# A two-layer decoder on eight cores: the ends and the seam of the graph layers reordered, and the first attention's weights as four tensors in HBM

### Which function is being tuned?

```python
x = _layernorm(x + linear_attn(x, Wq, Wk, Wv, Wo))        # feature map elu + 1
x = _layernorm(x + graph_attn(ctx_512, x, W0, ..., W1, ...))
x = _layernorm(x + ternary_swiglu_ffn(x, w1, w3, w2))
x = _layernorm(x + rope_causal_attn(x, Wq, Wk, Wv, Wo))    # 16 heads of 16
x = _layernorm(x + latent_cross_attn(x, ctx_512, Wq, w_kc_q, w_kc_kv, W_qr, W_kr, Wo))
x = _layernorm(x + top2_of_8_moe(x, gate, wi_0, wi_1, wo))

def gat_layer(x, adj, W, a_self, a_neigh, b):
    feat = jnp.einsum('nf,hfo->hno', x, W)
    attn_self = jnp.einsum('hno,ho->hn', feat, a_self)
    attn_neigh = jnp.einsum('hno,ho->hn', feat, a_neigh)
    e = attn_self[:, :, None] + attn_neigh[:, None, :]
    e = jax.nn.leaky_relu(e, LRELU_ALPHA)
    e = e + MASK_VAL * (1.0 - adj)[None, :, :]
    alpha = jax.nn.softmax(e, axis=-1)
    out = jnp.einsum('hnm,hmo->hno', alpha, feat) + b[:, None, :]
    out = jnp.transpose(out, (1, 0, 2)).reshape(out.shape[1], -1)
    return jax.nn.elu(out)
```

### What was edited?

The four weight matrices of the first attention become tensors of their own in HBM; their places in SBUF stay. In stage a the node features are made tile by tile between the turns, the first two edge sums move behind the output projection, ScalarE copies features and makes slopes after the attention's copies, the mask is made for each tile as soon as that tile is normed, and the first fillers go from 10 to 12. Units are divided by VectorE and GpSimd together throughout (units 9, 10 and 12 were GpSimd's alone). ScalarE moves a turned unit before the exponent of the current unit instead of after it. The first unit of the second layer has its edge sums, slopes and maxima split into halves with a bank and semaphores of their own. Fillers around the seam and the last unit are dropped or replaced by folds; one group of folds ("c", 2) moves from stage d to stage b; the rounding parts are handed out anew, and part 6 moves into stage c.

```diff
@@ -212,18 +213,18 @@
-        FOLDS = [("b", 0), ("b", 1), ("c", 0), ("c", 1), ("e", 0), ("e", 1), ("e", 2), ("e", 3), ("k", 0), ("k", 1),
-                 ("k", 2), ("c", 2), ("c", 3), ("k", 3)]
+        FOLDS = [("b", 0), ("b", 1), ("c", 0), ("c", 1), ("c", 2), ("e", 0), ("e", 1), ("e", 2), ("e", 3), ("k", 0), ("k", 1),
+                 ("k", 2), ("c", 3), ("k", 3)]
         FOLD_SIZE = {"b": 16, "c": 8, "e": 4, "k": 4}
         FOLD_ORDER = [(f, i) for f, (product, _) in enumerate(FOLDS) for i in range(FOLD_SIZE[product])]
-        FOLD_B, FOLD_Q, FOLD_O = 2, 13, 8
-        FOLD_BANKS = (5, 7, 5, 7, 5, 7, 7, 0, 7, 0, 5, 0, 0, 5)
-        FOLD_BESIDE = [0, 0, 4, 4, 4, 0, 3, 3, 6] + [4] * 4 + [0, 4, 4]
-        FOLD_BESIDE_D = 2
-
-
-        PART, BY_GPSIMD = 2 * HP // 3, (2, 3, 4, 7, 8)
-        TERNARY_BESIDE = {(0, 10): (0,), "nodes": (2,), "rows": (1,), (1, 1): (3,), (1, 3): (4,), (1, 10): (5,), "normalised": (6,)}
+        FOLD_B, FOLD_Q, FOLD_O = 2, 13, 9
+        FOLD_BANKS = (5, 7, 5, 7, 5, 7, 5, 7, 0, 7, 0, 5, 0, 5)
+        FOLD_BESIDE = [0, 0, 4, 4, 4, 0, 3, 3, 6] + [4] * 4 + [0, 4, 0]
+        FOLD_BESIDE_D = 1
+
+
+        PART, BY_GPSIMD = 2 * HP // 3, (1, 3, 4, 7, 8)
+        TERNARY_BESIDE = {(0, 10): (0,), "nodes": (1,), "rows": (3,), (1, 1): (4,), (1, 10): (2,), "normalised": (5,)}
@@ -241,7 +242,7 @@
-        DIVIDED_BY_BOTH = (*range(GH + 1), GH + 3, *range(GH + 5, UNITS))
+        DIVIDED_BY_BOTH = tuple(range(UNITS))
@@ -249,7 +250,7 @@
-            return (early if part < 7 else ptb_flat)[:, part % 6 * PART:(part % 6 + 1) * PART]
+            return (early if part < 6 else ptb_flat)[:, part % 6 * PART:(part % 6 + 1) * PART]
@@ -260,16 +261,17 @@
-        EDGE_BANKS = (0, 1, 6)
-
-
-        KEEP_BUSY_A = (10, 1, 8)
-        KEEP_BUSY = (6, 4, 5, 11)
+        EDGE_BANKS, HALF_BANK = (0, 1, 6), 3
+
+
+        KEEP_BUSY_A = (12, 1, 8)
+        KEEP_BUSY = (5, 4, 5, 11)
         KEEP_BUSY_E = (2,)
-        KEEP_BUSY_B = [3, 4] + [1] * 3 + [0, 1, 1] + [0, 2, 1, 1] + [1, 0, 1, 2]
-
-        KEEP_BUSY_SEAM = (2, 1, 3, 7)
+        KEEP_BUSY_B = [3, 4, 2, 2, 1, 0, 1, 1] + [0, 2, 1, 1] + [1, 0, 1, 0]
+
+        KEEP_BUSY_SEAM = (3, 4)
+        LAST_C = FOLD_ORDER.index((4, 0))
         ROW_BANKS, SUM_BANKS, LOGIT_BANKS = (3, 1), (0, 3), (3, 4)
@@ -290,13 +292,13 @@
             for i, what in enumerate(("wk", "wv", "wq")):
-                load(wa[:, 2 * i * D:2 * (i + 1) * D], a["wa"][:, 2 * i * D:2 * (i + 1) * D], what)
+                load(wa[:, 2 * i * D:2 * (i + 1) * D], a["wa_" + what[1]], what)
                 if what == "wv":
...
             load(ident_block[:], a["c_ident_block"], "ident")
-            load(wa[:, 6 * D:8 * D], a["wa"][:, 6 * D:8 * D], "wo")
+            load(wa[:, 6 * D:8 * D], a["wa_o"], "wo")
             load(X[:], a["x"], "x")
@@ -407,15 +409,14 @@
                     last.then_inc(nd_ps, 1)
-                node_features(0)
                 pe.wait_ge(ld["ident"], 16)
                 for t in range(TT):
+                    node_features(0, (t,))
                     pe.wait_ge(a_tok_done, t + 1)
...
                     last.then_inc(at_ps, 1)
-                    edge_sums(t)
                 pe.wait_ge(ld["wo"], 16)
@@ -424,7 +425,7 @@
                     last.then_inc(y_ready, 1)
-                for n in range(2, GH):
+                for n in range(GH):
                     if n == 5:
@@ -459,9 +460,9 @@
-            def node_features(l):
-                ps = claim(4, (ft_done, l + 1))
-                for t in range(TT):
+            def node_features(l, tiles=range(TT)):
+                ps = claim(4, (ft_done, l + 1)) if 0 in tiles else bank[4]
+                for t in tiles:
                     nodes = slice(t * P, (t + 1) * P)
@@ -469,7 +470,8 @@
                                              start=(c == 0), stop=(c == DC - 1))
-                last.then_inc(ft_ps, 1)
+                if TT - 1 in tiles:
+                    last.then_inc(ft_ps, 1)
@@ -480,9 +482,13 @@
                     to = ps[:, s * S:(s + 1) * S]
+                    if n == GH and s == 1:
+                        to = claim(HALF_BANK, (b_lr, n + 1))[:, s * S:(s + 1) * S]
                     pe.matmul(to, sel_r[:, h, :], trow[:, :], start=True, stop=False)
...
                                      start=False, stop=True)
+                    if n == GH and s == 0:
+                        last.then_inc(b_half_z, 1)
                 last.then_inc(b_z, 1)
@@ -573,7 +579,7 @@
                     if l:
-                        keep_busy(claim(2), KEEP_BUSY_SEAM[2])
+                        keep_busy(claim(2), KEEP_BUSY_SEAM[0])
                         edge_sums(first)
@@ -593,21 +599,21 @@
                         node_rows(1, 0)
-                        keep_busy(claim(5), KEEP_BUSY_SEAM[0])
                     else:
                         nodes_back(0)
-                        keep_busy(claim(3), KEEP_BUSY_SEAM[0])
+                        fold(LAST_C - 4, LAST_C)
                     gat_mix(2 * l + 1)
...
                         fold(folds_before(GH), folds_before(GH + 1))
-                        keep_busy(claim(3), KEEP_BUSY_SEAM[1])
                         node_rows(1, 1)
                     else:
-                        keep_busy(claim(3), KEEP_BUSY_SEAM[3])
+                        keep_busy(claim(3), KEEP_BUSY_SEAM[1])
+                        fold(LAST_C, LAST_C + 4)
                         nodes_back(1)
                 weight_sums(1)
-                fold_piece(4)
+                fold(LAST_C + 4, LAST_C + 8)
                 fold_piece(5)
+                fold_piece(6)
@@ -629,7 +635,7 @@
                         turn_context()
-                    fold_piece(6 + k)
+                    fold_piece(7 + k)
                 for t in range(TT):
@@ -645,8 +651,8 @@
             def stage_d():
-                fold_piece(6 + HC // 2)
-                fold_piece(10)
+                fold_piece(7 + HC // 2)
+                fold_piece(11)
                 keep_busy(claim(TURNED[1]), KEEP_BUSY[1])
@@ -732,7 +738,7 @@
                 for m in range(AH // 2):
-                    first = FOLD_ORDER.index((11, 0)) + FOLD_BESIDE_D * m
+                    first = FOLD_ORDER.index((12, 0)) + FOLD_BESIDE_D * m
                     fold(first, first + FOLD_BESIDE_D)
@@ -907,14 +913,12 @@
                 node_rows(0)
-                node_features(0)
                 for t in range(TT):
...
                     copy(at[:, :, t * P:(t + 1) * P], bank[2 + t][:, 0:D].rearrange("p (c n) -> p c n", c=DC)).then_inc(at_done, 1)
-                slopes(0)
-                slopes(1)
+                node_features(0)
                 weight_abs(0)
-                for n in range(2, 5):
+                for n in range(5):
                     slopes(n)
@@ -937,6 +941,14 @@
+
+            def slopes_by_halves(n):
+
+                act.wait_ge(b_exp, n - GH + 1)
+                for s, (summed, sloped) in enumerate(((b_half_z, b_half_lr), (b_z, b_lr))):
+                    act.wait_ge(summed, n + 1 if s else 1)
+                    act.activation(nl[:, n % GH, s * S:(s + 1) * S], bank[HALF_BANK if s else EDGE_BANKS[n % 3]][:, s * S:(s + 1) * S], ACT.Prelu,
+                                   alpha=1.0 / LRELU).then_inc(sloped, 1)
@@ -980,10 +992,12 @@
                         node_rows(1)
-                        slopes(GH)
+                        slopes_by_halves(GH)
                         slopes(GH + 1)
...
                         n = l * GH + k
+                        if k >= LAG and k - LAG < GH and by_act(n - LAG):
+                            move_turned(n - LAG)
                         if k < GH:
@@ -1000,20 +1014,20 @@
                         if 2 <= k < GH + 2:
-                            for f in range(4):
+                            for f in range(3):
                                 if folded_at(f) == n - 2:
...
                             node_exp(2 * l)
-                        if k >= LAG and k - LAG < GH and by_act(n - LAG):
-                            move_turned(n - LAG)
                         if n == 8 and l == 0:
                             weight_abs(1)
+                    if l:
+                        fold(3)
                     node_exp(2 * l + 1)
...
                 table(ACT.Silu)
-                fold(4)
-                fold(5)
+                for n in (4, 5, 6):
+                    fold(n)
@@ -1027,10 +1041,10 @@
                     copy(hg_hi[:, 2 * k:2 * k + 2, :], hg[:, k % 2, :].rearrange("p (a n) -> p a n", a=2)).then_inc(c_hi, 1)
-                    fold(6 + k)
+                    fold(7 + k)
                 table(ACT.Exp)
-                fold(6 + HC // 2)
-                fold(10)
+                fold(7 + HC // 2)
+                fold(11)
@@ -1063,8 +1077,8 @@
                         copy(ptd[:, m % 4, :], bank[6 + m % 2][:]).then_inc(d_eva, 1)
-                    if k in (4, 8):
-                        fold(11 + k // 8)
```

(24 more changed lines are left out.)

### What did one profiled run look like?

One profiled execution on the slowest core, in us unless ns is written; L12 is line 12 of the kernel. 1 busy time (PEld: TensorE's weight loads), 2 busy tenths in 40 slices (PEclk: granted clock), 3 DMA queues, 4 the chain that ended last, 5 costly groups with the idle time before them and its releaser, 6 DMA issues.

```text
span 180.0 us, 3007 instructions; the slowest of 8 cores (176.1 to 180.0 us)
## 1 busy us (share of the span) xinstructions
PE 163.9 (91%) x1042; PEld 122.3 (68%) x1042; DVE 98.1 (55%) x311; ACT 86.7 (48%) x242; POOL 47.5 (26%) x69
## 2 busy tenths in 40 slices
PE   6699999899999998889997999999998789999990
PEld 5387897768688885577866777876865556465660
DVE  1035488964789993745553779623487614611213
ACT  2022659757279965716652277832565510521220
POOL 2040023531955640495020144211133301000001
PEclk9999999859999999999999999999999999999997
DMA  6999999998000710200699500063000000000000
GB/s 109 241 343 258 231 293 432 257 326 283 25 0 0 285 69 0 87 7 0 165 358 314 216 2 4 0 197 153 4 0 2 0 4 0 0 0 0 0 0 29
DMA packets 5683, 21.11 MB, mean 117 GB/s; under 512 B 1253, under 2 KB 2277, under 8 KB 5093
## 3 DMA queue, kind: packets, MB, share of 16 engines
q1 hardware_dynamic: 5669, 20.93, 37.7%
HBM read 20.80 MB, written 0.13 MB: 116 GB/s over the span
## 4 chain that ended last, share of the span: by engine, by line
PE 53%; issue 18%; DVE 11%; ACT 8%; DMA 4%; POOL 2%; POOLq 0%; SPq 0%; DVEq 0%; ACTq 0%
PE bank L345 8%; PE bank L350 5%; PE bank L626 4%; DMA wa<-wa_dram 4%; PE bank L549 4%; PE bank L510 3%; ACT pb L992 3%; PE bank L694 2%; PE bank L542 2%; PE bank L805 2%; PE bank L556 2%; PE bank L721 2%; DVE nl L1222 2%; PE bank L672 2%; ACT pb L1090 2%
## 5 line engine op out<-in xcount | busy, mean ns | idle before, releaser
L350 PE MATMUL bank<-warm 128*128 128x512 f32 x82 | 28.2, 459 | 3.3 <-DVE warm L1175 1.4
L345 PE MATMUL bank<-ident_block,pb 128*128 128x128 f32 x128 | 21.3, 291 | 2.4 <-ACT pte L890 1.4
L1454 POOL TENSOR_TENSOR rstd<-mean_var,minus_half 128x1 f32<-128x1 f32 x9 | 5.2, 583 | 68.9 <-DVE mean_var L1162 68.9
L350 PEld LDWEIGHTS bank<-warm 128*128 128x128 f32 x82 | 16.1, 208 | 8.1 <-ACT ptb L890 1.6
L345 PEld LDWEIGHTS bank<-ident_block,pb 128*128 128x128 f32 x128 | 15.2, 149 | 9.0 <-issue 3.0
L1460 POOL TENSOR_SCALAR pb<-pb,sum_b 128x256 f32<-128x256 f32 x19 | 14.5, 767 | 16.6 <-DVE sum_b L1146 13.5
L992 ACT ACTIVATE pb<-nl,nmax_b 128x256 f32<-128x256 f32 x32 | 16.0, 505 | 4.2 <-DVE nmax_b L1222 4.2
L1222 DVE CUSTOM_DVE_ANT_0 nl<-nl,ft_mask 128x256 f32<-128x256 f32 x32 | 13.8, 473 | 0.5 <-ACT nl L946 0.2
L1427 DVE SCALAR_TENSOR_TENSOR ptb<-bank,combine,ptb 128x256 f32<-128x256 f32 x8 | 3.9, 484 | 14.0 <-ACT ptb L1113 14.0
L1046 ACT ACTIVATE pb<-fold_qr,nmin_d 128x256 f32<-128x256 f32 x16 | 8.0, 502 | 5.4 <-DVE nmin_d L1350 5.4
L1090 ACT ACTIVATE pb<-bank,nmax_e 128x256 f32<-128x256 f32 x16 | 7.5, 477 | 4.9 <-DVE nmax_e L1386 4.9
(11 more groups left out here) (193 smaller groups left out, 347.4 us busy)
## 6 DMA issues: line engine op xcount, KB each, us to landing
raw<-ffn_dram SPq DMA_DIRECT2D x3, 768.0 KB, 19.9
fold_o<-moe_dram SPq DMA_DIRECT2D x3, 768.0 KB, 7.2
raw<-moe_dram SPq DMA_DIRECT2D x3, 768.0 KB, 9.8
fold_q<-m_q_dram SPq DMA_DIRECT2D x1, 2048.0 KB, 27.7
fold_o<-m_o_dram SPq DMA_DIRECT2D x1, 2048.0 KB, 25.4
fold_kcq<-m_kcq_dram SPq DMA_DIRECT2D x1, 1536.0 KB, 18.8
fold_q<-moe_dram SPq DMA_DIRECT2D x2, 768.0 KB, 5.1
fold_kcq<-wd_qkv_dram SPq DMA_DIRECT2D x1, 1280.0 KB, 5.7
```

Source lines behind the costliest of these rows:

```text
L345: return pe.transpose(dst, src, ident[:])
L350: pe.matmul(b[:], warm[:, 0:P], warm[:], start=True, stop=True)
```

### How fast was the old version?

| | value |
|---|---|
| time before, median of 3 | 181.25 us (181.02 to 181.48) |
| the profiled execution, its own time | 181.74 us |
| its span on core 0, the slowest | 180.0 us (cores 176.1 to 180.0) |
| busy, core 0: PE, PEld, DVE, ACT, POOL | 163.9, 122.3, 98.1, 86.7, 47.5 us |
| chain that ended last | PE 53%, issue 18%, DVE 11%, ACT 8%, DMA 4%, POOL 2% |
| fillers on TensorE | 82 matmuls of 512 columns, 28.2 us busy |

### Faster or slower?

New time over old: 0.9626, so faster.

| | before | after |
|---|---|---|
| time, median of 4 | 181.37 us (181.02 to 181.76) | 174.42 us (174.23 to 174.55) |
| ratio, 95% interval | | 0.9626 (0.9591 to 0.9662) |
| profiled execution: its own time, span of the slowest core | 181.74, 180.0 us | 174.23, 172.4 us |
| spans of the cores | 176.1 to 180.0 us | 171.0 to 172.4 us |
| fillers on TensorE | 82, 28.2 us | 75, 25.2 us |

These times are from one measurement, and its chip is not on record.

What follows compares the result with a forecast made beforehand. A chain hopping between TensorE, ScalarE and VectorE was taken to set the end. Gains of 0.5, 0.7, 0.9, 1.2 and 0.3 us sum to 3.6 us, less 0.3 us for clock loss: 178.0 us, range 175.8 to 180.6 us.

Steps and rivals of the forecast that it cites:

- the term of zero for four weight tensors: First attention's weight loads: contiguous weights count as nothing, since the same bytes move in rows of the same length.
- Two more fillers: First attention: they cover about half of the wait for the weights ahead of the half-speed key matmuls; 0.5 us.
- The reordering of that stage: First attention: feature copy and two sets of edge sums leave the output projection's way, mask made tile by tile; 0.7 us.
- The clock: Slowest core: clock loss may hide gain, 0.3 us off; at worst about 182.0 us; slower by over 0.3% given 0.06.
- The seam between the graph layers: Between graph layers: fillers ahead of the mix go, VectorE does less, first slopes come by halves; 0.9 us.
- The second layer: Second graph layer: units 9, 10, 12 shared instead of GpSimd's alone, fillers and folds ahead of last unit go; 1.2 us.
- The folds out of the second attention: Second attention: eight matmuls leave for places where fillers stood; at most 0.3 us more.

Runs made afterwards that it cites:

- the other two kernels with 12 fillers and one tensor: Kernel after with one weight tensor, plus either ScalarE's moves behind the exponents (187.07 us) or the second layer's first unit whole (185.6 us).
- the later measurement: Kernel after with no edit, run again on the other chip: 191.23 us, beside 188.8 us for the kernel before.

### Why was the prediction right in direction and half the size?

**The weights' layout was counted as nothing; it is the largest single part, 2.5 us.** The step that failed is the term of zero for four weight tensors in place of column slices of one: the prediction said that the loads move the same bytes in rows of the same length. They do, but they land otherwise. The views of DMA issues (KB each, us from issue to landing), core 5 before and after:

```profile
wa<-wa_dram SPq DMA_DIRECT2D x4, 256.0 KB, 7.9
```

```profile
wa<-wa_k_dram SPq DMA_DIRECT2D x1, 256.0 KB, 3.2
wa<-wa_v_dram SPq DMA_DIRECT2D x1, 256.0 KB, 5.0
wa<-wa_q_dram SPq DMA_DIRECT2D x1, 256.0 KB, 5.2
wa<-wa_o_dram SPq DMA_DIRECT2D x1, 256.0 KB, 5.6
```

As slices of one tensor the four loads took a median of 6.5 to 8.2 us, by core, and the key weights 3.9 to 6.5 us; as tensors of their own the key weights took 3.1 to 4.2 us. On three of the four cores where the keys came late (waits of 1.5 to 2.4 us), the key matmuls then ran at about half speed, 3.4 to 3.6 us instead of 1.73; the fourth, after 1.44 us, took 1.97 us. With the weights alone put back into one tensor and the rest of the change kept, the kernel took 176.94 us against 174.42 us, key matmuls started at up to 8.2 us, and on the slowest core they took 3.62 us. That is the main cause of the miss: the start was 2.7 us shorter on the slowest core, and all of that came back with the one tensor (25.88 us to VectorE's first masked maximum, where the graph layers begin, before, 23.19 us after, 25.91 us with the one tensor). With the four tensors as the only edit of the kernel before, the slowest core came to that point at 24.2 us. Why slices with a pitch of 8 KB land later is not settled; what is seen is that one core of each pair was late before (key matmuls at 7.5 to 7.8 us, the other at 5.8 to 5.9 us), and that neither was after (5.6 to 6.7 us).

**Two more fillers were given 0.5 us for covering the wait and with it the slow key matmuls; on the slowest core they gave nothing.** With 12 fillers and the one tensor one core of eight still took 3.62 us for them, and it was the slowest (two cores in each of the other two kernels with 12 fillers and one tensor); before, with 10, it was three. Core 0 before had no speed to keep: each of its ten fillers took 628 to 792 ns, against 387 ns for the quickest later on, so they ran slowly already ahead of the wait, though the windows show a clock of 1.00 there. On core 7 the fall is in the clock too:

```profile
7.00:8.00 1.00, 0.28 (x1) 0.31 (x2) 0.00 (x0) 0.00 (x0) 0.00 (x0) 0.86 1.11 311
8.00:11.00 3.00, 3.00 (x8) 2.37 (x8) 0.00 (x0) 0.00 (x0) 1.89 (x1) 0.50 1.05 300
11.00:12.00 1.00, 1.00 (x6) 0.90 (x5) 0.60 (x1) 0.00 (x0) 0.00 (x0) 0.94 1.03 408
```

With four tensors the key weights are there at 4.2 to 5.3 us, and it is the fillers that the key matmuls wait for: they start at 5.6 to 6.7 us with 12 fillers, and started at 5.2 to 5.9 us with 10. The reordering of that stage was given 0.7 us; on the median core the first masked maximum came 0.9 us earlier with the one tensor kept (24.65 to 23.71 us), on the slowest 0.2 us.

**ScalarE's order of moves was read in the diff and left out of the sum; it is 1.0 to 1.1 us a core, and more where the clock falls.** Before, ScalarE moved the turned unit 1 behind the exponent of unit 4 (1.10 us), and TensorE waited for the bank that this move frees. Timeline and windows of core 0 before:

```profile
34.48 0.76 PE L350 MATMUL bank<-warm 128*128 128x512 f32 x1 [0.74 <-ACT ptb L890]
```

```profile
34.00:35.00 1.00, 0.52 (x1) 0.39 (x2) 0.96 (x5) 1.00 (x4) 0.08 (x1) 0.77 1.09 238
35.00:36.00 1.00, 1.00 (x7) 0.96 (x5) 1.00 (x4) 0.41 (x2) 0.82 (x1) 0.50 0.87 200
36.00:38.00 2.00, 2.00 (x10) 1.84 (x10) 1.40 (x8) 1.87 (x6) 0.89 (x1) 0.50 1.17 268
38.00:40.00 2.00, 2.00 (x17) 1.18 (x19) 0.85 (x3) 0.69 (x4) 0.03 (x1) 0.50 1.02 360
```

After the wait the clock goes from 1.00 to 0.50, that is from 2.4 to 1.2 GHz, for 6.8 us on this core; another core had the same a microsecond earlier. The six others had the same wait of 0.74 us and kept their clock. After the change, core 4:

```profile
31.54 0.70 PE L352 MATMUL bank<-warm 128*128 128x512 f32 x2
```

```profile
34.00:36.00 2.00, 2.00 (x27) 1.25 (x25) 1.85 (x8) 1.75 (x7) 0.95 (x2) 1.00 0.96 291
```

The first layer took 18.35 us against 21.57 us on the slowest cores. With the moves alone put first in the kernel before it took 18.3 us on every core (19.5 us on an undisturbed core before), and the kernel went from 180.91 to 178.95 us. With the moves put back behind the exponents in the kernel after, on a chip where some cores kept the full clock through that layer, it took 19.3 to 19.6 us on them against 18.3 us with the moves first; with one tensor besides, it took 19.3 us too. No core fell to half clock there: in these traces either the earlier moves or the added fillers were enough to prevent it, so the 2.1 us of half clock are not the moves' alone.

**The clock was read as a risk and was about half of the reward.** The prediction saw that core 0 at 0.975 stood 3.8 us above core 1 at 0.996, and took 0.3 us off for a gain that might be hidden. Yet the time is that of the slowest core, so whatever keeps that core from the half clock (1.6 us at the keys, 2.1 us in the first layer) counts in full: 3.7 of the 7.6 us between the slowest spans. Which cores fall was left open by the prediction, and is still: the same program loses it on some cores and not on others. Spans between cores shrank from 3.9 to 1.4 us.

**What held, and how well.** The seam between the graph layers: 0.9 us predicted, 0.47 us measured (3.64 to 3.17 us), right in direction and half the size. With the first unit of the second layer made whole again 0.4 us came back, so it is the halves; the fillers taken from ahead of the mix and VectorE's lighter work, which the prediction priced too, gave hardly anything. The second layer: 1.2 us predicted, 1.39 us measured (20.66 to 19.27 us), with GpSimd gone from the chain there; its parts were not run alone. The folds out of the second attention: at most 0.3 us predicted, 0.46 us measured; they were not run alone either.

**Not foreseen: 0.74 us given back in the feed-forward.** A rounding part moved from ahead of that stage into its loop, and VectorE's last rounding (0.67 us at 82.41 us of the chain after) now ends just before the output matmuls. Before, the same chain went from one matmul group straight to the next. That this part is the cause is read from the chain; it was not run alone.

The sum on the slowest cores: 2.69 us start, 3.22 first layer, 0.47 seam, 1.39 second layer, 0.46 second attention, less 0.74, is 7.5 us, against 7.6 us between the spans. Most terms of the forecast's own sum came near their size or half of it, while the layout, the order of the moves and the half clock were not in its sum.

### What carries over to other kernels?

Where the metric is the slowest of several cores, read the start and the clock of each core: one late load ahead of the first matmuls started them 2 us later than on the neighbour core, and on three of four such cores cost another 1.6 to 1.9 us of half speed. Look at the landing times of loads, not only at the bytes; weights as tensors of their own in HBM landed up to 3 us sooner here. But run the result on more than one chip: on both chips of the experiments the four-tensor kernels ran at a clock of 0.81 in 85 of 92 pairs, and were slower there than the kernel before. In an engine's program put the short instruction that frees another engine's buffer ahead of the long one that does not.

### What did the runs show of the hardware?

The granted clock had a third value besides 1.00 and 0.50: 0.81. On the two chips of the experiments it held from 10 to 12 us to 171 to 174 us of the span, or from 92 to 95 us to the end of TensorE's work, always on both cores of a pair. On the first of them, four-tensor kernels had it in 31 of 32 pairs, one-tensor kernels, the kernel before among them, in 0 of 108; the kernel after itself was not run there. On the other chip it was 54 of 60 pairs for four-tensor kernels, 22 of 36 for the kernel after with one tensor and an edit, 12 of 52 for the kernel before. A core of the kernel after took 188 to 190 us with it from the start, and 171 to 172 us without.

The first result had it too, but briefly. In the four executions behind the 174.42 us no core's mean clock is below 0.987, yet in the profiled one all four cores of one die (4 to 7) were at 0.81 for 5 us of the first attention. Core 7, and core 2 of the other die:

```profile
11.00:12.00 1.00, 1.00 (x9) 0.61 (x7) 0.30 (x1) 0.00 (x0) 0.00 (x0) 0.98 0.97 340
12.00:17.00 5.00, 5.00 (x24) 3.61 (x25) 3.55 (x12) 1.22 (x4) 0.00 (x0) 0.81 0.94 274
17.00:18.00 1.00, 1.00 (x6) 0.64 (x6) 0.10 (x1) 0.35 (x2) 0.00 (x0) 1.00 1.14 254
```

```profile
12.00:17.00 5.00, 4.81 (x27) 3.22 (x25) 3.67 (x12) 1.44 (x4) 0.00 (x0) 1.00 0.96 264
```

It cost some 0.4 us: core 7 reached its first masked maximum at 22.73 us and core 2 at 22.36 us, from key matmuls that started within 0.1 us of each other. So the 6.95 us were measured where this clock came and went; in the later measurement the same kernel kept it.

That it comes with more even and denser work on all cores is a guess that fits these counts; neither an early start nor running in step was shown to be the cause.

The Trainium skill, "TensorE: Matmul & The Clock Gate", section "Seeing it yourself", tells of a peak-current limit that takes a whole die to 13/16 of the clock (0.8125) once three of its cores run dense matmuls. The value agrees with the 0.81 here, and so does the whole die at once in the first result of the kernel after. Elsewhere the extent does not: in one execution of the kernel after cores 0 and 1 were at 0.84 in the mean while cores 2 and 3 of the same die were at 1.00, so the measurement has it by pairs as well.
